# A 32-row kernel written out row by row, with four 64-wide matmul stages on two column halves of the PE array

## The chip, the cores and the metric

The kernel runs on one core of one Trainium2 chip. The time is device microseconds of one execution, the median of several runs. PE is TensorE, DVE VectorE, ACT ScalarE, POOL GpSimd, SP the queue that issues most DMAs.

## The reference

x has 32 rows of 512 codes in 0 to 63; every row also has 512 positions in 0 to 1. Three parts follow one another, and rows don't touch one another.

```python
# 1. field (per row; S = 512 codes, 512 positions, D = 64)
h = gelu(conv1d(onehot(x), w1, b1, 3)); h = gelu(conv1d(h, w2, b2, 2))     # 128, then 64 channels
ctx = sigmoid(conv1d(h, w3, b3, 1))                                        # one gate per code
amps = emb[x] * ctx
for s in range(4):
    z = (pos[None, :] - center[:, None]) / width_s[:, None]
    total += exp(-0.5 * z * z) * cos(phase + 2 * pi * z) * amp * sw[s] ** 2  # 512 x 512
h = total.T @ amps                                                         # 512 x 64
# 2. attention
n = layernorm(h); h = h + sigmoid((n @ qw) @ n.T) @ n
# 3. routed feed-forward, one of 16 experts per block of 256 tokens
n = layernorm(h); f = relu(n @ Wi.T + bi)
for l in range(2): f = relu(f @ (Ws[l] + Wr[l, expert]).T + f + bs[l] + br[l, expert])
h = h + f @ Wo.T + bo
```

## The kernel before

Rows are pipelined: every engine has a `body(i)` that works on several rows at once, written as a fixed order of stages by hand. Row i+4's codes are loaded and compared (`one_hot`), row i+3 goes through conv1 and the gather of its parameters, row i+2 through conv2, the distances and the phases, row i+1 through conv3 and the gate, the sines and squares, row i through its 16 products, the field and the scores, rows i-1 and i-2 through the values and the feed-forward. Queues are in order; semaphores with running counts tie the engines together.

The work of one row, by engine, with its names:

- **POOL**: `phase` (L378, 16 operations of 512 elements, tile wave), `sum_scales` (L388, four pair sums of 1024 elements on prod; L391, one more sum of 512 for the first of them), `sum_experts` (L402, weff), `rstd` (L355, L357), `field_norm` (L366 and L368, xn).
- **DVE**: `product` (L912, 16 products of 512 elements; product 4t+3 completes what the t-th pair sum needs), `wrap` (L863, the shift of 2048 phases), `distances` (L855), `keep_params` (L872), the copies out of PSUM `copy_field` (ft, L920), `queries` (qt, L940), `values` (vt, L946), `bias_out` (ot, L989), the ReLUs (fh, L973 and L981) and the gate (gate_z L882, gate_d L888, embg L898).
- **ACT**: 16 exponentials (env, L444), four tanh (att, L489) for the sigmoid of the scores, GELUs, sines and squares, the gate's exponent (L464). In its order the first tanh stands ahead of the tenth exponential and of the gate's exponent.
- **PE**: `field` (acc, L642/L643, seven fp32 matmuls of 512 positions with 64 output rows), `conv2` (L606, five of these), `value` (L686, four), `ffn_out` (L726, one), `conv3` (L617), `conv1` (L592, bf16), `score` (L675), `ffn_in` (L706), `ffn_layer` (L718, 128x256), the transposes `turn_in` (L556) and `turn_out` (L562). An fp32 matmul shows as two matmul records and two weight loads.

In PE's order a row's second half is: the transposes of xn (`turn_normed`), the second feed-forward layer of the row before, conv2's last two taps, `query`, `ffn_out`, `turn_gate`, then scores and values. In DVE's order behind the last product stand vt, the shift L863, hm, then keep.

Rows -4 to 3 and 26 to 34 of the bodies are written out; rows 4 to 25 run in a hardware loop of two rows a turn (L277), in which the counts waited for are computed in registers. `wait_apart` (L235 to L240) puts two register additions behind some waits there:

```python
        def wait_apart(eng, sem, value):
            eng.wait_ge(sem, value)
            if type(value) is not int:
                eng.reg_add(met[eng.engine], met[eng.engine], 0)
                eng.reg_add(met[eng.engine], met[eng.engine], 0)
```

Of the kernel before, what the change touches and what calls it, by code (L numbers as in the profile page):

```python
# [8 lines left out]
ALU = mybir.AluOpType  # L22
# [4 lines left out]
C1, C2 = 128, 64  # L27
# [6 lines left out]
NBLK = ROUTE // B  # L34
BLK = S // NBLK
# [18 lines left out]
def bass_tower(nc, x, pos, emb, loc, w1e, w1o, b1, w2t, b2, w3t, b3, msw, sw, qw, route, wit, bi,  # L54
               wr, ws, wot, bo, const, out):
    ctx = ExitStack()
    with ctx:
# [21 lines left out]
        b2s = sb("b2s", [C2, 1])  # L79
        w3s = sb("w3s", [C2, T3])  # L80
# [7 lines left out]
        bos = sb("bos", [D, 1])  # L88
# [8 lines left out]
        h2 = sb("h2", [C2, S])  # L97
# [13 lines left out]
        ft = sb("ft", [D, S])  # L111
# [6 lines left out]
        xn = sb("xn", [P, NT, D])  # L118
        xt = sb("xt", [D, S])
        xsum = sb("xsum", [D, 1])  # L120
        qt = sb("qt", [D, S])
        att = [sb(f"att{k}", [P, S]) for k in range(2)]
        vt = sb("vt", [D, S])
# [9 lines left out]
        ot = sb("ot", [D, S])  # L133
# [6 lines left out]
        def bank(name):  # L140
# [88 lines left out]
        late_loads = ((b1s[:], b1), (w2s[:], w2t), (b2s[:], b2), (w3s[:], w3t),  # L229
                      (b3s[:], b3.broadcast_to([P, 1])), (qws[:], qw), (wss[:], ws), (wis[:], wit),  # L230
                      (bis[:], bi), (wos[:], wot), (bos[:], bo))
        LOADED, LOADED_LATE = 16 * len(loads), 16 * len(late_loads)

        met = {}

        def wait_apart(eng, sem, value):
            eng.wait_ge(sem, value)
            if type(value) is not int:
                eng.reg_add(met[eng.engine], met[eng.engine], 0)  # L240
                eng.reg_add(met[eng.engine], met[eng.engine], 0)

        FIRST, LAST = -4, B + 2
        LOOP_FROM, LOOP_TO = 4, B - 6

        class Seq:

            def __init__(self, i, r, inside, g=0):  # L250
                self.i, self.par, self.inside, self.g = i, r, inside, g
                self.r = (r + g) % 2

            def __add__(self, g):
                return Seq(self.i, self.par, self.inside, self.g + g)

            def __sub__(self, g):
                return self + (-g)

            @property  # L260
            def here(self):
                return self.inside or 0 <= self.i + self.g < B

            @property
            def n(self):
                return self.i + self.g

            def count(self, times=1, k=None):

                return self.i * times + (self.g * times + (times if k is None else k))  # L270

        def steps(eng, body):
            met[eng.engine] = eng.alloc_register("met")
            eng.reg_mov(met[eng.engine], 1)
            for i in range(FIRST, LOOP_FROM):
                body(Seq(i, i % 2, False))
            with eng.Fori(LOOP_FROM, LOOP_TO, 2) as j:  # L277
                if eng.engine == mybir.EngineType.Pool:
                    eng.wait_ge(dve_setup, met[eng.engine])
                for k in range(2):  # L280
                    body(Seq(j + k, (LOOP_FROM + k) % 2, True))
            if eng.engine != mybir.EngineType.Pool:
                eng.wait_ge(dve_setup, met[eng.engine])
            for i in range(LOOP_TO, LAST + 1):
                body(Seq(i, i % 2, False))
# [3 lines left out]
        def _(sp):  # L289
# [3 lines left out]
            def load_codes(q):  # L293
                if not q.here:
                    return
                if (q - 1).here:
                    wait_apart(sp, hot_made, (q - 1).count())
                else:
                    sp.wait_ge(pool_setup, 1)
# [4 lines left out]
            def load_positions(q):  # L304
                if not q.here:
                    return
                if (q - 1).here:
                    wait_apart(sp, xd_made, (q - 1).count(NT))
                sp.dma_start(posb[:], pos[bass.ds(q.n, 1), :].broadcast_to([P, S])).then_inc(pos_loaded, 16)

            def load_experts(q):
# [3 lines left out]
                wait_apart(sp, rid_loaded, q.count(16))  # L315
                if (q - 1).here:
                    wait_apart(sp, weff_made, (q - 1).count())
# [4 lines left out]
            def store(q):  # L322
                if not q.here:
                    return
                wait_apart(sp, res_made, q.count())
# [8 lines left out]
            steps(sp, body)  # L334
# [4 lines left out]
        def _(pool):  # L339
            pool.memset(xb[:], -1).then_inc(pool_setup, 1)  # L340
            pool.memset(h1[:], 0.0)
            pool.memset(gate_rows[:], 0.0)
# [730 lines left out]
```

## Time and profile before

| | |
|---|---|
| three runs | 1436.21, 1442.32, 1444.46 us; median 1442.32 |
| profiled execution | span 1436.8 us; the page gives no other time of it |
| PE | 1152.9 us busy, 80% |
| DVE | 1274.2 us, 89% |
| ACT | 914.6 us, 64% |
| POOL | 1241.2 us, 86% |
| mean granted TensorE clock | 0.874 |
| DMA | 30.46 MB, 21 GB/s |

### The profile page before, as it was taken

What the parts mean: (1) busy time and instruction counts of PE and PEld (TensorE: products, weight loads), DVE (VectorE), ACT (ScalarE), POOL (GpSimd) and SP (SyncE); (2) the same over time, 40 slices, a digit from 0 to 9 for tenths busy, and PEclk for the clock granted to TensorE, in tenths of its full rate; (3) what the DMA queues carried; (4) which work ended last, traced back from release to release, by engine and by line L of the source; (5) the groups of instructions that cost most, each with busy time, mean ns of one, the idle gap of its engine ahead of it and who ended that gap; (6) DMA issues with size and microseconds to landing.
All of it is one profiled execution on the core that took longest, in us unless ns stands there. A gap on an engine that the chain in (4) does not pass through costs nothing.

```text
span 1436.8 us, 15310 instructions
## 1 busy us (share of the span) xinstructions
PE 1152.9 (80%) x3554; PEld 391.0 (27%) x3584; DVE 1274.2 (89%) x2068; ACT 914.6 (64%) x1125; POOL 1241.2 (86%) x906
## 2 busy tenths in 40 slices
PE   5388877788888788988788978888787887887796
PEld 1122322222322222322222322222232222222232
DVE  4979999998899998989998998998989999988872
ACT  3767666667566677566677566667657667756631
POOL 5989998989989999898999899998999899998640
PEclk9679989989889988889988998989988889998766
DMA  2000010100000001000000001001000000000000
GB/s 64 23 15 23 26 27 8 27 19 26 26 26 10 23 18 26 26 26 11 22 18 26 26 26 26 7 18 26 26 26 26 7 19 26 19 19 11 12 11 8
DMA packets 37821, 30.46 MB, mean 21 GB/s; under 512 B 20832, under 2 KB 29536, under 8 KB 37792
## 3 DMA queue, kind: packets, MB, share of 16 engines
q1 hardware_dynamic: 36528, 29.76, 7.5%
q10 hardware_dynamic: 1264, 0.38, 0.1%
q8 instruction: 11, 0.18, 0.1%
q14 instruction: 18, 0.15, 0.0%
HBM read 25.93 MB, written 4.19 MB: 21 GB/s over the span
## 4 chain that ended last, share of the span: by engine, by line
DVE 31%; POOL 31%; PE 19%; issue 17%; ACT 1%; DVEq 1%; POOLq 0%; SPq 0%; DMA 0%; ACTq 0%
POOL wave L378 16%; DVE prod L912 15%; POOL prod L388 7%; PE cv L606 6%; POOL rs L357 4%; PE ff L718 3%; DVE wave L863 3%; PE ff L706 2%; DVE keep L872 2%; PE at L675 1%; DVE yn L965 1%; DVE gate_d L888 1%; POOL weff L402 1%; DVE fh L981 1%; DVE ot L989 1%
## 5 line engine op out<-in xcount | busy, mean ns | idle before, releaser
L378 POOL TENSOR_SCALAR wave<-xd,par 128x512 int32<-128x512 f32 x512 | 610.5, 1205 | 9.9 <-DVE xd L855 9.9
L912 DVE SCALAR_TENSOR_TENSOR prod<-wave,keep,env 128x512 f32<-128x512 f32 x512 | 559.9, 1137 | 4.6 <-ACT env L444 4.5
L388 POOL TENSOR_TENSOR prod<-prod 128x1024 f32<-128x1024 f32 x128 | 375.5, 2936 | 99.6 <-DVE prod L912 99.6
L514 ACT ACTIVATE wave<-wave 128x2048 f32<-128x2048 int32 x128 | 243.7, 1906 | 255.5 <-DVE wave L863 255.1
L444 ACT ACTIVATE env<-xd,keep 128x512 f32<-128x512 f32 x512 | 335.5, 710 | 0.4
L643 PE MATMUL acc<-prod,embg 128*64 128x512 f32 x256 | 157.6, 702 | 94.4 <-POOL prod L391 67.5
L863 DVE TENSOR_SCALAR wave<-wave 128x2048 int32<-128x2048 int32 x128 | 197.5, 1544 | 4.6 <-POOL wave L378 4.6
L606 PE MATMUL cv<-h,w2s 128*64 128x512 f32 x320 | 183.8, 714 | 0.0
L686 PE MATMUL fr<-att,xn 128*64 128x512 f32 x256 | 158.2, 729 | 0.0
L489 ACT ACTIVATE att<-at 128x512 f32<-128x512 f32 x128 | 75.7, 591 | 100.5 <-PE at L675 95.3
L675 PE MATMUL at<-qt,xt 64*128 64x512 f32 x256 | 132.3, 638 | 0.0
L981 DVE TENSOR_SCALAR fh<-ff,weff 128x256 f32<-128x256 f32 x128 | 55.9, 477 | 84.1 <-PE ff L718 83.7
L357 POOL TENSOR_TENSOR rs<-ve,mhalf 128x4 f32<-128x4 f32 x64 | 111.4, 1741 | 5.3
L642 PE MATMUL acc<-prod,embg 128*64 128x512 f32 x192 | 112.1, 668 | 0.4 <-POOL prod L388 0.4
L592 PE MATMUL cv<-hot,w 128*128 128x512 bf16 (+1 forms) x354 | 104.4, 402 | 8.8 <-issue 6.3
L643 PEld LDWEIGHTS acc<-prod,embg 128*64 128x64 f32 x256 | 35.8, 151 | 184.9 <-issue 164.4
L718 PE MATMUL ff<-fh,weff 128*128 128x256 f32 x256 | 77.4, 430 | 3.8 <-DVE fh L973 2.8
L606 PEld LDWEIGHTS cv<-h,w2s 128*64 128x64 f32 x320 | 46.3, 163 | 124.1 <-issue 123.9
L855 DVE TENSOR_SCALAR xd<-posb,cen 128x512 f32<-128x512 f32 x128 | 72.7, 571 | 0.0
L686 PEld LDWEIGHTS fr<-att,xn 128*64 128x64 f32 x256 | 36.9, 165 | 111.7 <-issue 68.5
L472 ACT ACTIVATE xt<-at 64x512 f32<-64x512 f32 x32 | 18.9, 590 | 73.6 <-PE at L556 73.6
L520 ACT ACTIVATE xd<-xd 128x2048 f32<-128x2048 f32 x32 | 61.1, 1908 | 5.5 <-DVE wave L863 4.0
(94 smaller groups left out, 1424.3 us busy)
## 6 DMA issues: line engine op xcount, KB each, us to landing
wex<-in_wr SPq DMA_DIRECT2D x64, 129.0 KB, 2.1
xb<-in_x SPq DMA_DIRECT2D x64, 128.0 KB, 3.0
posb<-in_pos SPq DMA_DIRECT2D x32, 256.0 KB, 3.1
out_h<-res SPq DMA_DIRECT2D x32, 128.0 KB, 2.6
rid<-in_route SPq DMA_DIRECT2D x32, 0.0 KB
w2s<-in_w2t ACTq DMA_DIRECT2D x1, 160.0 KB, 2.3
wss<-in_ws ACTq DMA_DIRECT2D x1, 129.0 KB, 3.4
w1f<-in_w1e SPq DMA_DIRECT2D x1, 128.0 KB, 2.5
```

Of the source, the lines that this page charges most:

```text
L357: pool.tensor_tensor(rs[:], ve[:], mhalf[:], ALU.pow).then_inc(done, 1)
L378: last = pool.tensor_scalar(wave[q.r][:, t, s, :].bitcast(I32), xd[q.r][:, t, :], par[q.r][:, t, INV + s:INV + s + 1], par[q.r][:, t, PHI: ...
L388: pool.tensor_tensor(prod[t][:, 0:2, :], prod[t][:, 0:2, :], prod[t][:, 2:4, :], ALU.add).then_inc(pair_summed, 1)
L444: act.activation(env[u % NENV][:], xd[q.r][:, t, :], ACT.Exp, scale=keep[:, t, NHALF + s:NHALF + s + 1]).then_inc(env_made, 1)
L514: act.activation(w, w.bitcast(I32), ACT.Sin, scale=TURN).then_inc(sin_done, 1)
L606: last = pe.matmul(cv[1][0:C2, :], w2s[:, c, :], h1[:, c:c + S], start=(c == 0), stop=(c == T2 - 1))
L643: pe.matmul(acc[0:D, :], embg[:, t, :], prod[t][:, 0, :], start=(t == 0), stop=(t == NT - 1)).then_inc(field_done, 1)
L675: pe.matmul(at[t % 2][:], xt[:, t * P:(t + 1) * P], qt[:], start=True, stop=True).then_inc(scored, 1)
L686: pe.matmul(fr[0:D, :], xn[:, t, :], att[t % 2][:], start=(t == 0), stop=(t == NT - 1)).then_inc(valued, 1)
L718: last = pe.matmul(ff[:, m * BLK:(m + 1) * BLK], weff[:, m, l * HID:(l + 1) * HID], fh[:, m * BLK:(m + 1) * BLK], start=True, stop=True)
L863: dve.tensor_scalar(w, w, 8, None, ALU.logical_shift_left).then_inc(phase_wrapped, 1)
L912: dve.scalar_tensor_tensor(out=prod[t][:, s, :], in0=wave[q.r][:, t, s, :], scalar=keep[:, t, AMP + s:AMP + s + 1], in1=env[u % NENV][:], ...
```

## The change

The loop, its registers and `wait_apart` are gone (plain `wait_ge` stands in its place); all 39 bodies are written out, and counts are constants. conv2, field, value and ffn_out issue, for each matmul of 512 positions, two of 256: positions 0 to 255 into PSUM partitions 0 to 63, positions 256 to 511 into partitions 64 to 127. The tiles that follow (h2, ft, vt, ot, and b2s, bos, xsum) become 128 partitions of half the width. conv3 takes its input from 128 partitions, with weights that are zero for the other half, as two matmuls of 256. ft, vt and ot are transposed by two 128x128 transposes instead of four of 64 rows. xn is written twice, side by side, so that its transpose fills both halves of the partitions of xt and the sum of xt stands in both.

```diff
-            with eng.Fori(LOOP_FROM, LOOP_TO, 2) as j:
...
+        def steps(body):
+            for n in range(FIRST, LAST + 1):
+                body(Row(n))
 
-        late_loads = (..., (b2s[:], b2), (w3s[:], w3t), ..., (bos[:], bo))
+        late_loads = (..., (b2s[0:C2, :], b2), (b2s[C2:P, :], b2), (w3s[0:C2, 0, :], w3t), (w3s[C2:P, 1, :], w3t),
+                      ..., (bos[0:D, :], bo), (bos[D:P, :], bo))
 
 POOL field_norm
-                pool.tensor_tensor(xn[:], hs[:], mean, ALU.subtract).then_inc(xn_centered, 1)
+                pool.tensor_tensor(xc[:], hs[:], mean, ALU.subtract).then_inc(xn_centered, 1)
                 pool.wait_ge(xn_centered, q.count())
-                pool.tensor_tensor(xn[:], xn[:], rs1[:].unsqueeze(2).broadcast_to([P, NT, D]), ALU.mult).then_inc(xn_made, 1)
+                once = xc[:].unsqueeze(2).broadcast_to([P, NT, 2, D])
+                scale = rs1[:].unsqueeze(2).unsqueeze(3).broadcast_to([P, NT, 2, D])
+                pool.tensor_tensor(xn[:], once, scale, ALU.mult).then_inc(xn_made, 1)
 
 PE conv2 (field, value and ffn_out alike)
-                    last = pe.matmul(cv[1][0:C2, :], w2s[:, c, :], h1[:, c:c + S], start=(c == 0), stop=(c == T2 - 1))
+                    for h in range(2):
+                        last = pe.matmul(cv[1][h * C2:(h + 1) * C2, 0:HALF], w2s[:, c, :],
+                                         h1[:, c + h * HALF:c + (h + 1) * HALF], start=(c == 0), stop=(c == T2 - 1))
 
 PE conv3
-                pe.matmul(cv[2][0:T3, :], w3s[:], h2[:], start=True, stop=True).then_inc(conv3_done, 1)
+                for h in range(2):
+                    last = pe.matmul(cv[2][0:T3, h * HALF:(h + 1) * HALF], w3s[:, h, :], h2[:], start=True, stop=True)
+                last.then_inc(conv3_done, 1)
 
 PE turn_out
-                for t in range(NT):
-                    last = pe.transpose(dst[:, t * D:(t + 1) * D], src[:, t * P:(t + 1) * P], ident[0:D, 0:D])
+                for j in range(2):
+                    last = pe.transpose(dst[:, j * P:(j + 1) * P], src[:, j * P:(j + 1) * P], ident)
 
 DVE
-                dve.tensor_copy(ft[:], acc[0:D, :]).then_inc(ft_made, 1)
+                dve.tensor_copy(ft[:], acc[:, 0:HALF]).then_inc(ft_made, 1)
-                dve.tensor_scalar(vt[:], fr[0:D, :], xsum[:, 0:1], 0.5, ALU.add, ALU.mult).then_inc(vt_made, 1)
+                dve.tensor_scalar(vt[:], fr[:, 0:HALF], xsum[:, 0:1], 0.5, ALU.add, ALU.mult).then_inc(vt_made, 1)
-                dve.tensor_scalar(ot[:], ff[0:D, :], bos[:, 0:1], None, ALU.add).then_inc(ot_made, 1)
+                dve.tensor_scalar(ot[:], ff[:, 0:HALF], bos[:, 0:1], None, ALU.add).then_inc(ot_made, 1)
```

PE, from conv3 to the first values of a row; x2 is two instructions of the program, each an fp32 matmul. Before:

```order
L617 MATMUL cv<-h,w3s 3x512
L556 MATMUL at<-cst,xn 64x128 x4
L718 MATMUL ff<-fh,weff 128x256 x2
L606 MATMUL cv<-h,w2s 64x512 x2
L664 MATMUL at<-xt,qws 64x512
L726 MATMUL ff<-fh,wos 64x512
L627 MATMUL cv<-cst,gate_rows 128x3 x12
L675 MATMUL at<-qt,xt 128x512 x2
L686 MATMUL fr<-att,xn 64x512
```

The same place in the changed kernel:

```order
L586 MATMUL cv<-h,w3s 3x256 x2
L522 MATMUL at<-cst,xn 128x128 x4
L696 MATMUL ff<-fh,weff 128x256 x2
L573 MATMUL cv<-h,w2s 64x256 x4
L639 MATMUL at<-xt,qws 64x512
L705 MATMUL ff<-fh,wos 64x256 x2
L597 MATMUL cv<-cst,gate_rows 128x3 x12
L650 MATMUL at<-qt,xt 128x512 x2
L662 MATMUL fr<-att,xn 64x256 x2
```

No stage has moved; the tiled ones are twice as many instructions of half the width.

POOL, from the phases ahead of the field's norm to xn, in the loop of before (ISA and REGISTER_ALU rows are the loop's register work):

```order
L378 TENSOR_SCALAR wave<-xd,par 128x512 x4
L238 REGISTER_ALU
L240 ISA
L355 TENSOR_SCALAR ve<-mv 128x4
L357 TENSOR_TENSOR rs<-ve,mhalf 128x4
L240 ISA x2
L366 TENSOR_TENSOR xn<-hs,mv 128x256
L368 TENSOR_TENSOR xn<-xn,rs 128x256
```

and in the changed kernel:

```order
L338 TENSOR_SCALAR wave<-xd,par 128x512 x8
L313 TENSOR_SCALAR ve<-mv 128x4
L315 TENSOR_TENSOR rs<-ve,mhalf 128x4
L324 TENSOR_TENSOR xc<-hs,mv 128x256
L328 TENSOR_TENSOR xn<-xc,rs 128x512
```

The register rows have gone, and the second operation on xn writes 512 elements instead of 256.

## Rows read from the trace of the kernel before

**Rows 1.** The page, part 1: busy us, share of the span, instructions.

```profile
PE 1152.9 (80%) x3554; PEld 391.0 (27%) x3584; DVE 1274.2 (89%) x2068; ACT 914.6 (64%) x1125; POOL 1241.2 (86%) x906
```

**Rows 2.** Timeline of POOL, an undisturbed row: start us, us, instruction, [idle before <-releaser].

```profile
1215.01 2.80 POOL L388 TENSOR_TENSOR prod<-prod 128x1024 f32<-128x1024 f32 x1 [0.63 <-DVE prod L912]
1219.77 4.11 POOL L388 TENSOR_TENSOR prod<-prod 128x1024 f32<-128x1024 f32 x1 [1.95 <-DVE prod L912]
1223.84 1.28 POOL L402 TENSOR_TENSOR weff<-wex,wss 128x516 f32<-128x516 f32 x1
...
1265.53 1.28 POOL L402 TENSOR_TENSOR weff<-wex,wss 128x516 f32<-128x516 f32 x1
```

**Rows 3.** Timeline of DVE, the end of the same row.

```profile
1212.10 0.73 DVE L989 TENSOR_SCALAR ot<-ff,bos 64x512 f32<-64x512 f32 x1
...
1219.61 0.73 DVE L946 TENSOR_SCALAR vt<-fr,xsum 64x512 f32<-64x512 f32 x1
1220.28 1.21 DVE L863 TENSOR_SCALAR wave<-wave 128x2048 int32<-128x2048 int32 x1
...
1221.74 2.32 DVE L872 COPY keep<-par 128x320 f32<-128x320 f32 x1
```

**Rows 4.** Timeline of POOL: the first weff, and the one 29 rows later.

```profile
111.91 1.26 POOL L402 TENSOR_TENSOR weff<-wex,wss 128x516 f32<-128x516 f32 x1
...
1350.71 2.17 POOL L402 TENSOR_TENSOR weff<-wex,wss 128x516 f32<-128x516 f32 x1
```

**Rows 5.** Timelines of POOL, then DVE, where a long row begins (796).

```profile
780.03 2.35 POOL L388 TENSOR_TENSOR prod<-prod 128x1024 f32<-128x1024 f32 x1
...
793.60 2.61 POOL L388 TENSOR_TENSOR prod<-prod 128x1024 f32<-128x1024 f32 x1 [1.95 <-DVE prod L912]
796.17 2.17 POOL L402 TENSOR_TENSOR weff<-wex,wss 128x516 f32<-128x516 f32 x1
...
780.22 2.18 DVE L888 TENSOR_SCALAR gate_d<-gate_e 128x4 f32<-128x4 f32 x1 [0.64 <-ACT gate_e L464]
...
794.11 3.19 DVE L863 TENSOR_SCALAR wave<-wave 128x2048 int32<-128x2048 int32 x1
```

**Rows 6.** Timeline of PE: undisturbed row, then the row ahead of a long one.

```profile
1240.57 1.93 PE L606 MATMUL cv<-h,w2s 128*64 128x512 f32 x4
...
1245.27 1.98 PE L675 MATMUL at<-qt,xt 64*128 64x512 f32 x4
...
772.30 2.48 PE L606 MATMUL cv<-h,w2s 128*64 128x512 f32 x4
...
777.56 1.98 PE L675 MATMUL at<-qt,xt 64*128 64x512 f32 x4
```

**Rows 7.** Groups by form (busy us, mean ns); single lines of POOL (ns min/median/max).

```profile
L606 PE MATMUL cv<-h,w2s 128*64 128x512 f32 x320 | 183.8, 714 | 0.0
...
L718 PE MATMUL ff<-fh,weff 128*128 128x256 f32 x256 | 77.4, 430 | 3.8 <-DVE fh L973 2.8 <-DVE fh L981 1.0
...
L981 DVE TENSOR_SCALAR fh<-ff,weff 128x256 f32<-128x256 f32 x128 | 55.9, 477 | 84.1 <-PE ff L718 83.7
...
L391 POOL TENSOR_TENSOR prod<-prod x32: 1263/1336/1606, 62.9 to 1374.3; 128x512 f32<-128x512 f32 x32
...
L368 POOL TENSOR_TENSOR xn<-xn,rs x32: 612/613/1073, 85.3 to 1400.8; 128x256 f32<-128x256 f32 x32
```

**Rows 8.** Chain that ended last, in order of time, last two rows.

```profile
1378.02 1.90 PE fr L686 x2
...
1387.23 2.09 PE fr L686 x4
...
1411.47 2.83 PE fr L686 x6
...
1430.49 1.98 PE ff L726 x2
```

**Rows 9.** Busy us by stretch: length, PE, PEld, DVE, ACT, POOL, PE clock.

```profile
1370.00:1385.00 15.00, 15.00 (x28) 4.77 (x27) 14.97 (x19) 6.72 (x12) 8.82 (x4) 0.50 0.00 0
```

More of the change, by code:

```diff
@@ L254, in __add__, with __init__ @@
+        class Row:
+            def __init__(self, n):
+                self.n, self.r, self.here = n, n % 2, 0 <= n < B
             def __add__(self, g):
-                return Seq(self.i, self.par, self.inside, self.g + g)
+                return Row(self.n + g)
             def __sub__(self, g):
[L258 to L266, printed above, removed]
@@ L268, in count @@
-            def count(self, times=1, k=None):
[L270 to L276, printed above, removed]
-            with eng.Fori(LOOP_FROM, LOOP_TO, 2) as j:
[L278 to L285, printed above, removed]
+                return Row(self.n - g)
@@ L342, in _ @@
             pool.memset(gate_rows[:], 0.0)
+            pool.memset(w3s[:], 0.0)
             pool.memset(mhalf[:], -0.5).then_inc(pool_setup, 1)
@@ L641, in field @@
                     pe.wait_ge(pair_summed, q.count(NT, t + 1))
-                    pe.matmul(acc[0:D, :], embg[:, t, :], prod[t][:, 1, :], start=False, stop=False)
-                pe.matmul(acc[0:D, :], embg[:, t, :], prod[t][:, 0, :], start=(t == 0), stop=(t == NT - 1)).then_inc(field_done, 1)
+                    for h in range(2):
+                        pe.matmul(acc[h * D:(h + 1) * D, 0:HALF], embg[:, t, :], prod[t][:, 1, h * HALF:(h + 1) * HALF],
+                                  start=False, stop=False)
+                for h in range(2):
+                    last = pe.matmul(acc[h * D:(h + 1) * D, 0:HALF], embg[:, t, :], prod[t][:, 0, h * HALF:(h + 1) * HALF],
+                                     start=(t == 0), stop=(t == NT - 1))
+                last.then_inc(field_done, 1)
             def turn_field(q):
@@ L674, in score @@
                     pe.wait_ge(att_made, (q - 1).count(NT))
[L675 removed]
+                pe.matmul(at[t % 2][:], xt[0:D, t * P:(t + 1) * P], qt[:], start=True, stop=True).then_inc(scored, 1)
             def value(q, t):
@@ L685, in value @@
                 pe.wait_ge(att_made, q.count(NT, t + 1))
-                pe.matmul(fr[0:D, :], xn[:, t, :], att[t % 2][:], start=(t == 0), stop=(t == NT - 1)).then_inc(valued, 1)
+                for h in range(2):
+                    last = pe.matmul(fr[h * D:(h + 1) * D, 0:HALF], xn[:, t, 0, :], att[t % 2][:, h * HALF:(h + 1) * HALF],
+                                     start=(t == 0), stop=(t == NT - 1))
+                last.then_inc(valued, 1)
             def turn_values(q):
@@ L725, in ffn_out @@
                 pe.wait_ge(layer_relu, q.count(NL))
-                pe.matmul(ff[0:D, :], wos[:], fh[:], start=True, stop=True).then_inc(fout_done, 1)
+                for h in range(2):
+                    last = pe.matmul(ff[h * D:(h + 1) * D, 0:HALF], wos[:], fh[:, h * HALF:(h + 1) * HALF],
+                                     start=True, stop=True)
+                last.then_inc(fout_done, 1)
             def turn_result(q):
@@ L763, in body @@
                 value(i, 1)
-            gather(Seq(-3, 1, False, 3))
-            steps(pe, body)
+            gather(Row(0))
+            steps(body)
         @block.vector
```

111 lines of the change are left out of this document (54 added, 57 removed).

## The prediction

> **What bounds the kernel now.** I read the busy times first, then the timelines of POOL and DVE over one undisturbed row, then the starts of the rows, then PE.
>
> The page says that DVE is busy 89% of the span, POOL 86% and PE 80% [rows 1]. So PE is not the fullest engine, although the change works mostly on PE. The shares don't say that DVE and POOL hinder one another; the timelines do. In the row that ends at 1223.84, DVE's copy into keep takes 2.32 us [rows 3], an operation on 320 elements, and it ends at 1224.06, 0.18 us behind POOL's last pair sum (1219.77 + 4.11) [rows 2]. The reader is to see one engine standing still while the other runs. The same sum of POOL takes 4.11 us here and 2.61 us at 793.60, where DVE's shift of the wave (L863) takes 3.19 us in place of 1.21 [rows 2, 3, 5]. Whichever of the two gets in first is undisturbed, and the other waits it out. Operations of DVE that read PSUM (ot, vt) keep their 0.73 us beside POOL's sums [rows 3]. A row is therefore about the sum of POOL's work and of DVE's work that uses SBUF twice; 2.6 us of POOL's idle time (0.63 and 1.95) is spent waiting for products which DVE was kept from making [rows 2].
>
> This is what the Trainium skill says, SBUF — State Buffer, "Who interferes with whom": DVE and GpSimd share one port pair, held exclusively for an instruction. The trace agrees with its 2.32 us.
>
> How long is a row? POOL adds the expert weights (weff) once in each. From the first at 111.91 to 1350.71 are 29 rows [rows 4]: 1238.8 / 29 = 42.72 us. An undisturbed one outside the loop takes 1265.53 - 1223.84 = 41.69 us [rows 2]. By the starts of weff in POOL's timeline, ten of the 29 rows are long: their weff takes 2.17 us, as at 796.17 [rows 5], and they last 44.26 us on average, the other nineteen 41.91. So the ten long rows cost 10 x 2.35 = 23.5 us, and the loop about 0.2 us for each of its ordinary rows.
>
> What makes a long row is decided in the one before. There the gate's exponent is late: gate_d starts at 780.22, after POOL's first pair sum (780.03), and waits it out for 2.18 us [rows 5]. DVE is then behind, and the last pair sum starts with L863 too late to get in before it. The gate's exponent comes behind the first tanh on ACT, which follows the first score on PE. In the undisturbed row scores begin 1245.27 - 1240.57 = 4.70 us after conv2's last two taps, in that one 777.56 - 772.30 = 5.26 us, and the taps took 2.48 in place of 1.93 us, since PE was at its lower clock [rows 6].
>
> **The change, part by part.**
> 1. *Four stages on PE.* Seven matmuls of 512 positions for the field, five for conv2, four for the values, one for the output: 17 in a row. Each is two records; four records take 1.93 us [rows 6], so one matmul 0.95 us net of overlap. As two of 256 on different column halves they cost 0.95 again if they run one after the other, and 0.48 if side by side. No row of before shows a matmul in the second half, so both ends stay. I take 0.48: the 256-wide L718 takes 430 ns a record against 714 for L606 [rows 7], so half the width does halve the streaming, and nothing in their data ties the halves together. The Trainium skill, TensorE: Matmul & The Clock Gate, Part 3, says the same of column groups; by its 2.38 times for three of them, two would give an estimated 0.5 us. PE loses 17 x 0.47 = 8 us a row, nearly all of it beside DVE and POOL. What counts is that the first score comes 3 x 0.47 = 1.4 us earlier behind the normalised turn (two taps and the output matmul). gate_d missed its place by 0.2 us in the row before a long one (780.22 against 780.03) [rows 5], so this margin should remove most long rows. I take seven of ten: 7 x 2.35 = -16.4 us. Ends: none gone (0), all gone (-23.5).
> 2. *xn is written twice over.* POOL's second operation makes 512 elements instead of 256. It took 0.61 us [rows 7]; a two-input operation on 512 takes 1.26 to 1.34 (L391) [rows 7]. That is +0.66 us on POOL and on the shared port, with nothing to hide it: 29 x 0.66 = +19.1 us. Ends: the difference of the minima (0.65) and of L391's median (0.72), so 18.9 to 20.9. The turn of xn loads 128 columns of weights instead of 64; I put that at 0.1 to 0.2 us in front of the second layer's ReLU, where DVE waits but POOL's wave operations keep the port used: 0.
> 3. *ft, vt, ot from 64x512 to 128x256.* DVE's fh of 128x256 takes 477 ns [rows 7], vt and ot 0.73 us [rows 3]: -0.26 us each. ot is hidden, since the product behind it waits for POOL anyway; ft is hidden by POOL's wave operation that blocks xd. vt is not: POOL's last sum waits for L863, which follows vt. So -0.26 us a row, 29 x 0.26 = -7.5 us. It also brings L863 in 0.26 us earlier, on the good side of that race. If the cover of ot went (POOL waiting there), it too would give 0.26.
> 4. *The loop and its register operations.* Ordinary rows go from 41.91 to the 41.69 of the row outside: 0.2 x 22 rows in the loop, cut by the share of long ones: -3 us. Ends 0 and -5. The whole program must now be fetched as it runs, but the last nine rows already are written out, and they show no slower pace [rows 2].
> 5. *gelu2, the turns, w3s.* ACT's gelu2 gets shorter, conv3's two halves cost as one, the turns of ft, vt and ot are two instead of four; a few more loads and a memset run before the first row. Beside other work: 0.
> 6. *The last row and a half*, where PE is on the chain. Row 30: values of 1.90 us, twice, and 2.09 [rows 8] halve by 2.9, of which I keep 2.5, since DVE's products follow. Row 31: 2.83 and 1.98 [rows 8] halve by 2.4, one more pair of values and one output matmul of about 1 us each by 1.0. Four results of 0.26 on DVE give 1.0, xn takes back 0.8. Together -6. Ends -3 and -8.
>
> Sum: -16.4 + 19.1 - 7.5 - 3 - 6 = -13.8 us. Span 1436.8 - 13.8 = 1423.0 us. The page has no time but the span; the median of the three runs is 1442.3, 5.5 above it, so 1428.5, rounded to 1428 us. About 0.5% (7 us) is what a measurement can tell from no change.
>
> **Rivals.**
> - *A, slower: PE falls to its lower clock oftener.* The row that speaks for it: from 1370 to 1385 PE was busy all 15 us and yet was granted 0.50 [rows 9]. There two records take 1.90 us [rows 8], where four took 1.93 in the undisturbed row [rows 6]: what stands between xn and the first score takes twice as long, and the gain of 1.4 us is gone. The change takes 8 of PE's 36 us a row away (1152.9 / 32) and leaves it idler. If 15 rows are long instead of three, that adds 12 x 2.35 = 28 us: 1456. It decides from about six long rows (1435.5). Against it: a tiled stage at the lower clock still takes no longer than the untiled one at the higher. Chance 0.24. The Trainium skill, TensorE: Matmul & The Clock Gate, Part 1, says that an idle PE is throttled to half rate; by that rule this case would be the likelier.
> - *B, slower: the halves don't run side by side*, so the change doesn't do what it says. Then part 1 gives 0, the drain 0, the rest stays: +19.1 - 7.5 - 3 = +8.6, or 1451. For it: nothing in the trace shows a pair in parallel. Chance 0.12.
> - *C, faster: every long row goes and ot's 0.26 is exposed too.* 7 more from part 1, 7 more from ot: 1414. For it: POOL idles 2.6 us a row waiting for DVE [rows 2]. Chance 0.15.
> - *D, the gains and xn cancel*: four or five long rows remain and the drain gives 3: 1438. Chance 0.09.
>
> **How the numbers follow.** The forecast has 0.40; its own range is 1418 to 1437. D is within the bound. Faster: 0.9 of the forecast's 0.40, all of C, and a little of D, 0.53. Slower: A's 0.24 less a fifth, and most of B's 0.12: 0.30. The rest, 0.17, is the same. The range leaves out the better part of C's good end and the upper end of A: 1408 to 1460.
>
> **What would show it.** Right: tiled matmuls start in pairs, four records of conv2 (now eight) take about 1.0 us at 2.4 GHz; xn's second operation takes 1.27; vt 0.48; POOL's last sum 3.85; at most three or four weffs of 2.17 us; undisturbed rows near 42.1 us. Wrong: rows of 44 us as many as before or more, with the first score late and a granted clock below 0.85 (A); conv2 unchanged (B); undisturbed rows well above 42.4 us, which would mean that more than xn was added to the shared port.

## The result, and the profile after

| | before | after |
|---|---|---|
| median (lowest to highest) of four executions each | 1442.14 us (1436.21 to 1444.46) | 1386.11 us (1379.18 to 1396.86) |
| ratio, 95% interval | | 0.9621 (0.9566 to 0.9675) |
| span of the profiled execution | 1436.8 us | 1384.9 us |
| mean granted TensorE clock | 0.874 | 0.751 |

The changed kernel is 3.8% faster, 56 us. The prediction said 14 us and a range down to 1408: right sign, a quarter of the size, and the result lies outside the range.

The page of the changed kernel, parts 1 and 4. PE and DVE have become less busy [rows 1], and POOL, at 93%, more:

```profile
PE 1017.7 (73%) x4514; PEld 437.5 (32%) x4544; DVE 1171.4 (85%) x2068; ACT 912.3 (66%) x1125; POOL 1285.9 (93%) x907
...
POOL 83%; issue 10%; PE 4%; DVE 3%; SPq 0%; POOLq 0%; DMA 0%; ACT 0%; DVEq 0%; ACTq 0%
```

Where the time went is read from the weffs, one a row. Timeline of POOL, the first and the one 29 rows later, as in [rows 4]:

```profile
109.41 2.17 POOL L362 TENSOR_TENSOR weff<-wex,wss 128x516 f32<-128x516 f32 x1
...
1299.90 1.28 POOL L362 TENSOR_TENSOR weff<-wex,wss 128x516 f32<-128x516 f32 x1
```

29 rows now take 1190.5 us, before 1238.8: 48.3 of the 51.9 us of span. The start gives 2.5 (109.41 for 111.91) and what follows the thirtieth weff 1.1 (85.0 for 86.1). Of the 29 rows only the first is long (43.7 us, weff 2.17). The other 28 take 40.8 to 41.0 us; the ordinary rows of before take 41.9 on average, and only one of the nineteen is as short (40.9).

One row of the changed kernel, timeline of POOL:

```profile
562.90 1.27 POOL L362 TENSOR_TENSOR weff<-wex,wss 128x516 f32<-128x516 f32 x1
...
574.21 1.86 POOL L315 TENSOR_TENSOR rs<-ve,mhalf 128x4 f32<-128x4 f32 x1
...
576.92 1.04 POOL L328 TENSOR_TENSOR xn<-xc,rs 128x512 f32<-128x512 f32 x1
577.94 13.21 POOL L338 TENSOR_SCALAR wave<-xd,par 128x512 int32<-128x512 f32 x8
591.12 2.78 POOL L348 TENSOR_TENSOR prod<-prod 128x1024 f32<-128x1024 f32 x1
593.98 1.60 POOL L351 TENSOR_TENSOR prod<-prod 128x512 f32<-128x512 f32 x1
595.53 8.41 POOL L348 TENSOR_TENSOR prod<-prod 128x1024 f32<-128x1024 f32 x3
603.90 1.27 POOL L362 TENSOR_TENSOR weff<-wex,wss 128x516 f32<-128x516 f32 x1
```

and the same stretch of the undisturbed row of before:

```profile
1239.02 10.25 POOL L378 TENSOR_SCALAR wave<-xd,par 128x512 int32<-128x512 f32 x8
1249.24 2.78 POOL L388 TENSOR_TENSOR prod<-prod 128x1024 f32<-128x1024 f32 x1
...
1253.39 2.79 POOL L388 TENSOR_TENSOR prod<-prod 128x1024 f32<-128x1024 f32 x1
1256.82 2.80 POOL L388 TENSOR_TENSOR prod<-prod 128x1024 f32<-128x1024 f32 x1 [0.63 <-DVE prod L912]
1261.57 4.01 POOL L388 TENSOR_TENSOR prod<-prod 128x1024 f32<-128x1024 f32 x1 [1.96 <-DVE prod L912]
```

The two stretches show a trade. The first sum now starts 28.2 us into the row (591.12 - 562.90), before 25.4 (1249.24 - 1223.84): the eight waves take 3 us longer. From the first sum to the next weff it is 12.8 us, before 16.3: no idle time stands there, where there was 2.6 us, and the last three pair sums take 8.4 us, where they took 9.6 (2.79 + 2.80 + 4.01). Timeline of DVE in the next row, which has the same times:

```profile
624.42 1.39 DVE L896 SCALAR_TENSOR_TENSOR prod<-wave,keep,env 128x512 f32<-128x512 f32 x2
...
625.82 1.39 DVE L896 SCALAR_TENSOR_TENSOR prod<-wave,keep,env 128x512 f32<-128x512 f32 x2
...
628.32 0.41 DVE L882 TENSOR_TENSOR embg<-keep,gate 128x256 f32<-128x256 f32 x1
...
633.43 3.70 DVE L896 SCALAR_TENSOR_TENSOR prod<-wave,keep,env 128x512 f32<-128x512 f32 x2 [0.73 <-ACT env L404]
639.59 0.48 DVE L930 TENSOR_SCALAR vt<-fr,xsum 128x256 f32<-128x256 f32 x1 [2.47 <-PE fr L662]
```

and one wave of POOL in the same row:

```profile
624.36 3.50 POOL L338 TENSOR_SCALAR wave<-xd,par 128x512 int32<-128x512 f32 x1
```

Four products (624.42 to 627.2) run at 0.7 us each, with only gate_z (0.15 us) between the second and the third, while that wave of POOL stands still. Fourteen of the 16 have started before the first sum at 632.13; in the row of before shown above it was ten. DVE then has 2.47 us to spare ahead of vt. I call this the **short form** of a row. POOL is busy 1171.3 of the 1191 us from 109 to 1300, so POOL has hardly any idle time left. But standing still counts as busy, and so this does not say that less work on POOL would make the row shorter; e8 and e18 below try that.

### The profile page after: what moved, and what is told of

Read it like the earlier page. It is cut to its first block, busy times and chain, and to the rows that moved or that the text cites. A ratio compares the mean times of both kernels' runs of the same rounds, so it can differ in the third digit from the quotient of the medians.

```text
span 1384.9 us, 15008 instructions
## 1 busy us (share of the span) xinstructions
PE 1017.7 (73%) x4514; PEld 437.5 (32%) x4544; DVE 1171.4 (85%) x2068; ACT 912.3 (66%) x1125; POOL 1285.9 (93%) x907
## 4 chain that ended last, share of the span: by engine, by line
POOL 83%; issue 10%; PE 4%; DVE 3%; SPq 0%; POOLq 0%; DMA 0%; ACT 0%; DVEq 0%; ACTq 0%
POOL wave L338 48%; POOL prod L348 20%; POOL rs L315 5%; POOL prod L351 3%; POOL weff L362 3%; POOL ve L313 2%; POOL xc L324 1%; DVE prod L896 1%; PE ff L696 1%; PE at L650 1%; POOL xn L328 1%; PE ff L684 0%; PE cv L558 0%; PE fr L662 0%; DVE gate_d L872 0%
## 5 line engine op out<-in xcount | busy, mean ns | idle before, releaser
L338 POOL TENSOR_SCALAR wave<-xd,par 128x512 int32<-128x512 f32 x512 | 671.7, 1326 | 9.8 <-DVE xd L839 9.8
L896 DVE SCALAR_TENSOR_TENSOR prod<-wave,keep,env 128x512 f32<-128x512 f32 x512 | 499.5, 1015 | 21.8 <-ACT env L404 21.8
L348 POOL TENSOR_TENSOR prod<-prod 128x1024 f32<-128x1024 f32 x128 | 356.3, 2801 | 15.3 <-DVE prod L896 15.3
L847 DVE TENSOR_SCALAR wave<-wave 128x2048 int32<-128x2048 int32 x128 | 217.7, 1702 | 1.3 <-POOL wave L338 1.3
L616 PE MATMUL acc<-prod,embg 128*64 128x256 f32 x512 | 95.8, 457 | 162.7 <-POOL prod L351 162.3
L650 PE MATMUL at<-qt,xt 64*128 64x512 f32 x256 | 179.4, 835 | 16.0 <-DVE qt L924 16.0
L573 PE MATMUL cv<-h,w2s 128*64 128x256 f32 x640 | 121.9, 530 | 0.0
L662 PE MATMUL fr<-att,xn 128*64 128x256 f32 x512 | 121.9, 595 | 0.0
L516 PE MATMUL ff<-cst,yn 128*64 128x128 f32 x128 | 21.3, 292 | 101.1 <-DVE yn L949 101.1
L650 PEld LDWEIGHTS at<-qt,xt 64*128 64x128 f32 x256 | 57.0, 246 | 83.7 <-issue 56.5
```

What stands on the lines that cost most here:

```text
L338: last = pool.tensor_scalar(wave[q.r][:, t, s, :].bitcast(I32), xd[q.r][:, t, :], par[q.r][:, t, INV + s:INV + s + 1], par[q.r][:, t, PHI: ...
L348: pool.tensor_tensor(prod[t][:, 0:2, :], prod[t][:, 0:2, :], prod[t][:, 2:4, :], ALU.add).then_inc(pair_summed, 1)
L573: last = pe.matmul(cv[1][h * C2:(h + 1) * C2, 0:HALF], w2s[:, c, :], h1[:, c + h * HALF:c + (h + 1) * HALF], start=(c == 0), stop=(c == T2 ...
L616: last = pe.matmul(acc[h * D:(h + 1) * D, 0:HALF], embg[:, t, :], prod[t][:, 0, h * HALF:(h + 1) * HALF], start=(t == 0), stop=(t == NT - 1))
L650: pe.matmul(at[t % 2][:], xt[0:D, t * P:(t + 1) * P], qt[:], start=True, stop=True).then_inc(scored, 1)
L662: last = pe.matmul(fr[h * D:(h + 1) * D, 0:HALF], xn[:, t, 0, :], att[t % 2][:, h * HALF:(h + 1) * HALF], start=(t == 0), stop=(t == NT - 1))
```

## The experiments

A row is called long where its weff takes 2.17 us. The 29 rows are those of [rows 4]. Each median is of four or more executions, and each ratio is to runs of the kernel before on the same chip. Long rows and row lengths are those of the one profiled execution, which is not always near the median: it is the fastest of e1, e2 and e9, and the slowest of e6, e7, e11, e12 and e15.

| run | median us | ratio (95%) | long of 29 | mean row us |
|---|---|---|---|---|
| before | 1442.1 | | 10 | 42.72 |
| after | 1386.1 | 0.962 (0.957 to 0.968) | 1 | 41.05 |
| e1_unroll | 1428.9 | 0.993 (0.989 to 0.996) | 8 | 42.27 |
| e2_loop | 1426.9 | 0.991 (0.988 to 0.994) | 21 | 42.34 |
| e3_wide_results | 1430.9 | 0.993 (0.989 to 0.996) | 29 | 42.70 |
| e4_serial_halves | 1389.8 | 0.964 (0.959 to 0.968) | 6 | 41.36 |
| e5_wide_vt | 1388.8 | 0.961 (0.955 to 0.967) | 6 | 41.37 |
| e6_wide_ot | 1390.4 | 0.962 (0.959 to 0.965) | 8 | 41.48 |
| e7_wide_ft | 1429.2 | 0.988 (0.984 to 0.992) | 29 | 42.67 |
| e8_five_slots | 1413.5 | 0.979 (0.976 to 0.982) | 20 | 42.07 |
| e9_ft_wide_from_row_12 | 1405.8 | 0.976 (0.969 to 0.983) | 17 | 41.80 |
| e10_one_delay | 1391.4 | 0.965 (0.958 to 0.971) | 4 | 41.36 |
| e11_ft_wide_held_sum | 1421.7 | 0.984 (0.978 to 0.990) | 29 | 42.39 |
| e12_five_slots_held_sum | 1411.8 | 0.976 (0.970 to 0.982) | 22 | 42.30 |
| e13_ft_wide_small_op | 1403.6 | 0.976 (0.970 to 0.982) | 12 | 41.87 |
| e14_loop_on_others | 1423.3 | 0.988 (0.983 to 0.993) | 26 | 42.54 |
| e15_loop_on_dve_pool | 1399.2 | 0.972 (0.967 to 0.976) | 13 | 41.83 |
| e16_xn_written_again | 1448.5 | 1.006 (1.004 to 1.009) | 29 | 43.31 |
| e17_vt_ot_wide | 1401.3 | | 6 | 41.37 |
| e18_xc_on_vectore | 1384.3 | 0.967 (0.959 to 0.975) | 16 | 41.10 |

**Which part of the change carries it.** e1 is the kernel before with its bodies written out, nothing else; e2 is the changed kernel with the loop and `wait_apart` put back; e3 has ft, vt and ot 512 elements wide again; e4 issues one column half after the other.

```diff
 e3                                                   (vt and ot alike)
-                dve.tensor_copy(ft[:], acc[:, 0:HALF])
+                dve.tensor_copy(ft[:], acc[:, 0:HALF].unsqueeze(1).broadcast_to([P, 2, HALF]))
 e4                                                   (conv2; field alike)
-                for c in taps:
-                    for h in range(2):
+                for h in range(2):
+                    for c in taps:
```

> Only the loop is undone: the kernel before with its 39 bodies written out, wide operations and single matmuls as before. Theory P (the gain comes from PE's halves, which bring products and gate forward): the written-out rows of before still held long rows, so this stays near 1438 us, 1432 to 1442, with rows of 41.7 and 44 us mixed. Rival L (the loop's register work cost more than the 0.2 us a row I gave it): near 1405 us or below, all rows about 41.7 us. Rival V (DVE's narrow results): as P.

> The changed kernel with the loop, its register counts and its register additions put back. Theory P: the halves carry the gain, so 1388 to 1395 us, and POOL stays without waits, rows 41.1 to 41.4 us. Rival L: most of the gain is gone, above 1415 us, with long rows back. Rival V: as P.

> The changed kernel with ft, vt and ot written from 128x512 elements again (the 256 columns are read twice over), so that these three take about 0.73 us instead of 0.48; PE works as in the changed kernel. Theory P: DVE has room once it is ahead, so 1386 to 1392 us. Rival V (the 0.26 us of vt ahead of the shift decides who gets the port): rows of 44 us come back, above 1405 us. Rival L: as P.

> The changed kernel with the two halves one after the other where a stage has several matmuls: conv2 issues all its taps of one half, then those of the other, and the field both products of one half, then of the other. Five of 17 taps and six of seven field matmuls lose most of their overlap, values and output keep it; DVE and POOL have the same instructions. Theory P: conv2 takes 1.9 us for two taps again, the first score comes 0.9 us later, part of the gain goes: 1392 to 1412 us. If PE's speed does not matter at all (rivals L and V): 1384 to 1390 us.

Neither the loop's removal (e1) nor the rest of the change (e2) gives more than 1% alone; together they give 3.8%. A sum of terms does not do that. And e3 keeps PE's column halves, yet stands where e1 does, which has none. Its rows also carry the 0.43 us more for xn, so PE's saving gives nothing that shows beyond that cost. e1 lies in neither range that was expected of it, and e2 and e3 refute theory P, by which the halves carry the gain.

e4 said less than it was meant to. Eight conv2 records of the changed kernel take 1.08 us where four took 1.93 [rows 6], and in e4 it is no different (timelines of PE, after and then e4):

```profile
620.54 1.08 PE L573 MATMUL cv<-h,w2s 128*64 128x256 f32 x8
```

```profile
629.87 1.09 PE L573 MATMUL cv<-h,w2s 128*64 128x256 f32 x8
```

The halves still ran side by side although one is issued behind the other. So no run shows the short form without PE's gain, and whether that gain is needed for it stays open. e4's expectation of 1392 to 1412 us if PE's speed matters was therefore not put to the test.

**Which of the three results.** e5, e6 and e7 are e3's edit for vt, ot and ft alone, e17 for vt and ot together.

> The changed kernel with vt alone 512 elements wide (+0.26 us a row on VectorE). Theory G (a gate of time: VectorE has slack in the 41.0 us rows, and the loss of 45 us with all three results wide comes only once embg and the last products no longer fall ahead of GpSimd's sums): in the changed kernel vt is followed by VectorE work beside GpSimd's last sum, and 2.5 us of idle stand ahead of it, so 1386 to 1392 us. Rival S (each wide result costs its share, the loss adds up): a third of 45 us, 1397 to 1405 us.

> The changed kernel with ot alone 512 elements wide. ot stands among the products, ahead of the last five. Theory G: the last products end 0.26 us later, still ahead of the sum that wants them, 1386 to 1392 us. Rival S: 1397 to 1405 us.

> The changed kernel with ft alone 512 elements wide. ft stands ahead of the first products and of embg. Theory G: embg falls 0.26 us later, still 3.5 us ahead of the first sum (it starts 24.4 us into the row, the sum 28.2), 1386 to 1392 us; if one of the three tips the rows over, it is this one, as it is the only one ahead of embg. Rival S: 1397 to 1405 us.

> The changed kernel with vt and ot both 512 elements wide and ft narrow. If of the three results ft alone decides which form the rows take: 1386 to 1393 us, beside 1431 us with all three wide. If what counts is VectorE's total of work in a row (0.53 us more here, 0.27 us with ft alone): 1429 us or more.

ft alone does what all three do: 1429, where e7's expectation said at most 1405. e3's rival V had forecast that time, but by vt, which is the wrong one of the three. vt alone and ot alone cost nothing that shows. e17's four executions went from 1383.0 to 1421.8 us, too wide for a ratio, and its median lies in neither range expected. The profiled one (1392.9) enters the short form at its seventh row and keeps it, with 0.53 us more of DVE's work a row than the changed kernel, twice what e7 adds. So DVE's total of work doesn't rule out the form, and ft's place counts more than its size; how often e17 finds the form, and whether vt and ot together put it at risk, is open. The chain of e7 has turned round:

```profile
DVE 49%; POOL 17%; issue 16%; PE 15%; ACT 2%; ACTq 0%; DMA 0%; SPq 0%; POOLq 0%; DVEq 0%
```

**Does the form hold by itself?** e9 widens ft from row 12 on, e10 puts two more multiplications ahead of xn in row 12 alone.

```diff
 e9
+                if q.n < 12:
+                    dve.tensor_copy(ft[:, 0, :], acc[:, 0:HALF]).then_inc(ft_made, 1)
+                else:
+                    dve.tensor_copy(ft[:], twice(acc)).then_inc(ft_made, 1)
 e10
+                if q.n == 12:
+                    for k in range(2):
+                        pool.tensor_tensor(xs[k][:], once, scale, ALU.mult)
```

> The changed kernel, with ft narrow in rows 0 to 11 and 512 elements wide in the rows after. Theory H (the two row lengths, 41.0 us and 42.6 us, are both self-holding: whichever the rows have fallen into they keep, and ft's width only keeps them from entering the short one): the short rows go on after row 12, 1386 to 1393 us. Rival R (ft's width decides in each row by itself): some 18 rows of 42.65 in place of 41.0, 1410 to 1420 us.

> The changed kernel with two extra multiplications of 512 elements on GpSimd (about 2.1 us, into spare memory) ahead of xn, in row 12 alone. Theory H (self-holding): the one delay throws the rows into the 42.6 us form, and they keep it: 17 rows by 1.6 us and the 2 us, 1410 to 1418 us. Rival R (each row decides by itself): 2 us and at most one or two long rows, 1388 to 1392 us.

My theory H fell in both: 1405.8 us lies above its 1386 to 1393 for e9 and just below the 1410 to 1420 of its rival, and 1391.4 below its 1410 to 1418 for e10. After the one delay (at 580.1) three weffs show what follows, timeline of POOL:

```profile
608.44 2.18 POOL L366 TENSOR_TENSOR weff<-wex,wss 128x516 f32<-128x516 f32 x1
...
652.02 2.17 POOL L366 TENSOR_TENSOR weff<-wex,wss 128x516 f32<-128x516 f32 x1
...
695.13 1.28 POOL L366 TENSOR_TENSOR weff<-wex,wss 128x516 f32<-128x516 f32 x1
```

Two long rows, then short ones to the end: with ft narrow the short form draws the rows back. In e9 they are short up to the first wide ft and long from then on. The last narrow row and the first wide one, POOL:

```profile
532.78 1.86 POOL L315 TENSOR_TENSOR rs<-ve,mhalf 128x4 f32<-128x4 f32 x1
...
536.50 13.20 POOL L338 TENSOR_SCALAR wave<-xd,par 128x512 int32<-128x512 f32 x8
549.66 2.77 POOL L348 TENSOR_TENSOR prod<-prod 128x1024 f32<-128x1024 f32 x1
...
562.43 1.27 POOL L362 TENSOR_TENSOR weff<-wex,wss 128x516 f32<-128x516 f32 x1
...
573.62 1.37 POOL L315 TENSOR_TENSOR rs<-ve,mhalf 128x4 f32<-128x4 f32 x1
...
589.08 2.77 POOL L348 TENSOR_TENSOR prod<-prod 128x1024 f32<-128x1024 f32 x1
...
601.98 2.18 POOL L362 TENSOR_TENSOR weff<-wex,wss 128x516 f32<-128x516 f32 x1
605.36 0.33 POOL L313 TENSOR_SCALAR ve<-mv 128x4 f32<-128x4 f32 x1 [1.21 <-DVE mv L797]
```

and DVE:

```profile
532.55 1.22 DVE L850 TENSOR_SCALAR wave<-wave 128x2048 int32<-128x2048 int32 x1
...
573.74 1.21 DVE L850 TENSOR_SCALAR wave<-wave 128x2048 int32<-128x2048 int32 x1
...
588.79 10.80 DVE L899 SCALAR_TENSOR_TENSOR prod<-wave,keep,env 128x512 f32<-128x512 f32 x5
...
599.91 3.19 DVE L850 TENSOR_SCALAR wave<-wave 128x2048 int32<-128x2048 int32 x1
```

Narrow ft: DVE's shift starts at 532.55, ahead of rs at 532.78, and rs takes 1.86 us. Wide ft: the shift comes at 573.74, behind rs at 573.62, and rs takes 1.37. POOL is ahead by that, its waves are done sooner, and the first sum starts 26.6 us into the row and not 28.2. That looks like a gain, and the row is in fact only 39.5 us. But the last products now fall among the sums: five of them take 10.80 us. DVE reaches its second shift late (3.19 us beside the last sum), weff meets it (2.18), and ve then waits 1.21 us for DVE. The next row's rs and xn come 2 us later in it, and it takes 41.65 us. The two rows together (81.2 us) are still 0.7 us shorter than two short ones; the loss is in those that follow, first 41.7 to 42.3 us, later 42.4 to 42.9. **Here an engine that gets ahead loses it again, and more, in the rows behind.**

This order tips the rows over in e9, but it does not mark the form. In the kernel before rs starts 0.22 us behind the shift in 27 of the 29 rows, as in the short form. And in e7 it does so in 14 of the 29, all of them long. One such row of e7, POOL and then DVE:

```profile
636.70 1.87 POOL L315 TENSOR_TENSOR rs<-ve,mhalf 128x4 f32<-128x4 f32 x1
...
640.97 10.27 POOL L338 TENSOR_SCALAR wave<-xd,par 128x512 int32<-128x512 f32 x8
651.21 2.78 POOL L348 TENSOR_TENSOR prod<-prod 128x1024 f32<-128x1024 f32 x1
...
665.83 2.18 POOL L362 TENSOR_TENSOR weff<-wex,wss 128x516 f32<-128x516 f32 x1
...
636.48 1.21 DVE L850 TENSOR_SCALAR wave<-wave 128x2048 int32<-128x2048 int32 x1
```

What marks it is how many of the 16 products have started before the first sum; here ten. Counted in the timelines of the changed kernel and of e2 to e18, 18 profiled executions with 29 rows each: in all 243 rows with 13 or more, the weff that closes the row is short, and in all 279 with 12 or fewer it is long. (The kernel before and e1 have no row with 13, and all of theirs with 10 or 11 close with a short weff.) That is a count and no experiment, but it fits what the rows show: products left over run among the sums, and the shift behind them meets the last sum and weff.

**More work on POOL makes it faster.** If that order is what tips the rows, then with ft wide a small operation ahead of rs should bring the short form back (e13).

```diff
+                pool.tensor_scalar(spare[:, i.n + 4, :], mhalf[:], 1.0, LN_EPS, ALU.mult, ALU.add)
                 rstd(i, mv1, ve1, rs1, aggr1, var1, rstd1)
```

> ft wide in all rows, as in e7, and one more GpSimd instruction of 128x4 (0.25 us, into spare memory) ahead of ve and rs of the field. Theory O (the order of two instructions decides): with ft wide, GpSimd's rs starts 0.1 us ahead of VectorE's wrap, takes 1.4 us in place of 1.9, GpSimd gets one wave ahead, its first sum comes 1.5 us earlier, and the last four products each wait for a sum; 0.25 us more work on GpSimd puts rs behind the wrap again, so more work is faster: 1388 to 1400 us. Rival W (the amount of work decides): 1429 us as in e7, or 1430 to 1437 us.

It does for 17 of the 29 rows: 1403.6 us where e7 took 1429.2, with work added on both engines. The range asked for was missed by 4 us, since the form is held less well. Timelines of POOL and then of DVE, a short row:

```profile
291.37 0.20 POOL L372 TENSOR_SCALAR spare<-mhalf 128x4 f32<-128x4 f32 x1
...
291.98 1.87 POOL L316 TENSOR_TENSOR rs<-ve,mhalf 128x4 f32<-128x4 f32 x1
...
291.77 1.21 DVE L852 TENSOR_SCALAR wave<-wave 128x2048 int32<-128x2048 int32 x1
```

rs is behind the shift again (291.98 and 291.77) and takes 1.87 us. But it is so in six rows, too, that close with a long weff. So 0.2 us of delay on POOL brings the short form back in part; that it does so by this order alone is not shown, since the same delay was not tried at another place.

**Less work on POOL.** e8 writes 320 elements of xn and not 512; e12 is e8, and e11 is e7, with the first sum held until embg is done; e18 lets DVE make xc in its idle time; e16 makes xn's multiplication twice in every row.

```diff
 e8
+                pool.tensor_tensor(xn[:, 0:NT, :], xc[:], scale, ALU.mult)
+                pool.tensor_tensor(xn[:, NT:NT + 1, :], xc[:, 0:1, :], scale[:, 0:1, :], ALU.mult).then_inc(xn_made, 1)
 e11, e12 (sum_scales)
+                if t == 0:
+                    pool.wait_ge(embg_made, q.count())
 e18 (pool's instruction moved)
+                dve.tensor_tensor(xc[:], hs[:], mean, ALU.subtract).then_inc(xn_centered, 1)
 e16
+                pool.tensor_tensor(xs[:], once, scale, ALU.mult)
```

> The changed kernel with xn written as five slots of 64 (256 elements and 64) where the change writes eight (512): each slot pair of neighbours serves as the doubled operand of a transpose, so GpSimd writes 320 elements in place of 512. If GpSimd is the bound of the 41.0 us rows, its 0.2 to 0.4 us less goes straight into the row, 6 to 12 us less than the changed kernel: 1374 to 1380 us. If VectorE or the order of the contention decides, 1384 to 1390 us. A second small GpSimd instruction could take the gain back: 1386 us.

> Five slots of xn, and GpSimd's first sum waits for embg. With five slots alone the rows went 40.1, 43.2, 42.9 us, and in the short one the first sum came 2.7 us earlier than in the changed kernel, ahead of embg. If holding it back keeps the order of the 41.0 us rows, GpSimd's 0.15 to 0.4 us a row less shows: 1374 to 1385 us, faster than the changed kernel. If not, 1400 to 1414 us.

> ft wide in all rows, and GpSimd's first sum of a row waits for embg too. In the 42.6 us rows embg starts 0.5 us after that sum and takes 2.57 us in place of 0.41. If this collision is what keeps the products late, the wait costs GpSimd 1 us and gives VectorE 2.1 us back: rows of 41.0 to 42.0 us, 1388 to 1412 us. If the lateness comes from the second pair of fh alone (it follows GpSimd's xn by way of TensorE's order), the rows stay at 42.6 or grow: 1428 to 1440 us.

> The changed kernel with xc (the centered tokens, 0.6 us of GpSimd and 0.1 us between) made by VectorE in the 1.5 us in which it waits ahead of fh. GpSimd is busy through all of the 41.0 us rows, so 0.7 us a row less there makes 1365 to 1372 us, the fastest of all, if the rest of the row moves up with it and keeps its order (xn, and so the second pair of fh, would come 0.7 us earlier too). If GpSimd's first sum gets ahead of the products as with five slots, the rows fall into the long form: 1405 to 1430 us.

> The changed kernel with xn's multiplication made a second time into spare memory in every row, 1.0 us more on GpSimd behind xn. If GpSimd bounds the short rows and the order holds: 32 rows by 1.0 us, 1416 to 1422 us. If GpSimd had slack: 1386 to 1395 us. If the order breaks, up to 1440 us.

e8 is 27 us slower than the change although it has less to do. A row of it, POOL and then DVE:

```profile
578.39 1.27 POOL L362 TENSOR_TENSOR weff<-wex,wss 128x516 f32<-128x516 f32 x1
...
603.86 2.78 POOL L348 TENSOR_TENSOR prod<-prod 128x1024 f32<-128x1024 f32 x1
...
604.36 2.57 DVE L882 TENSOR_TENSOR embg<-keep,gate 128x256 f32<-128x256 f32 x1
```

The first sum starts 25.5 us into the row and embg 0.5 us behind it, for 2.57 us and not 0.41. This row takes 40.1 us, the two behind it 43.2 and 42.9. No expectation of e8 had that; the slowest said 1390. The hold takes that collision away, and it is not enough: e12 and e8 are equal, and the profiled execution of e11 has all rows still long. Its median is 7.5 us below e7's, but the intervals of the two ratios overlap. e18 is the same picture in its simplest form, though its work is moved to DVE and not saved. It alternates 39.4 and 42.4 us for much of the run, mean 41.1, and comes out equal to the changed kernel (1384.3 and 1386.1), outside both ranges expected. What POOL gains in one row it gives back in the next. e16 shows the other side: 1 us more on POOL pushes all rows into the long form, 43.3 us, and with it the whole change is 0.6% slower than the kernel before. The form costs more here than the work: 32 rows by 1.0 us would be 1418 us, and it took 1448.5, above all that was expected.

**Where the loop does its harm.** e14 has the loop on SP, ACT and PE, e15 on DVE and POOL.

> The changed kernel with the loop and its register work put back on SyncE, ScalarE and TensorE, and VectorE and GpSimd written out. If the loop spoils the short rows by its work between the instructions of VectorE and GpSimd: 1386 to 1395 us here. If by TensorE's or ScalarE's lateness: 1420 to 1428 us, as with the loop on all engines (1427).

> The other half: the loop and its register work on VectorE and GpSimd alone. 1420 to 1428 us if it is these two that spoil the short rows, 1386 to 1395 us if not.

e14 came out where it was expected if TensorE's or ScalarE's lateness does the harm (1420 to 1428), e15 4 us above the range in which DVE and POOL do none. Groups of weff (ns min/median/max) in e14, then in e15:

```profile
L398 POOL TENSOR_TENSOR weff<-wex,wss x32: 1189/2176/2181, 110.4 to 1393.3; 128x516 f32<-128x516 f32 x32
```

```profile
L398 POOL TENSOR_TENSOR weff<-wex,wss x32: 1191/1275/2179, 110.2 to 1374.1; 128x516 f32<-128x516 f32 x32
```

On the three other engines it costs nearly all of the 41 us of e2, 37 (26 long rows), on DVE and POOL 13 (13 long rows). Which of the three it is was not tried; PE, which sits between xn and fh, is the one I would suspect.

## Why the prediction was wrong, point by point

- **What bounds.** Shown right: DVE and POOL hinder one another, and weff's 2.17 us marks the long rows. Wrong was the sentence "A row is therefore about the sum of POOL's work and of DVE's work that uses SBUF twice". The idle time, the waves' length and the last sum's are no fixed costs: they depend on what meets what, and both forms of the row have about the same work in them. What marks a long row was read rightly for the kernel before: of the eleven rows that close with a long weff, ten have embg 2.8 us or more behind the first sum, and no other row has. It is no mark for the changed kernel's runs: in e7 embg is 0.49 us behind in 16 rows, as in ordinary rows of before, and all close with a long weff.
- **Step 1, PE.** "If side by side" holds: 1.08 us for eight records, 1.0 forecast. Nine of ten long rows went, I said seven. But two sizes were off. PE's busy time fell by 4.2 us a row and not 8 (1152.9 - 1017.7 us in 32 rows). And the first score comes 4.0 us behind conv2's last taps (620.54), 0.7 us earlier than the 4.70 of [rows 6] and not 1.4; it now waits for DVE's qt for a part of that:

```profile
624.55 1.98 PE L650 MATMUL at<-qt,xt 64*128 64x512 f32 x4 [0.51 <-DVE qt L924]
```

  Nor is an earlier score shown to be the cause: e3 and e7 have the same matmuls on PE and 29 long rows.
- **Step 2, xn.** Mis-sized. The group of xn in the changed kernel:

```profile
L328 POOL TENSOR_TENSOR xn<-xc,rs x32: 1040/1041/1042, 84.1 to 1344.8; 128x512 f32<-128x512 f32 x32
```

  1.04 us, 1.27 forecast by the nearest row L391: +0.43 over the 0.61 of [rows 7] and not +0.66, 12 us and not 19.
- **Step 3, the narrow results: the step that failed.** vt was given -7.5 us and ft "hidden: 0". It is the other way round. vt is worth nothing that shows (e5). The shift behind it stands still beside POOL's sum anyway; it takes 2.74 us in the changed kernel, and in e5, with vt 0.27 us longer, so much less (timeline of DVE in e5):

```profile
689.95 2.46 DVE L850 TENSOR_SCALAR wave<-wave 128x2048 int32<-128x2048 int32 x1
```

  ft is worth 43 us (1429.2 - 1386.1), not by a path that it makes shorter but by the form that the rows take. The first wide ft of e9 shows how it tips them: rs gets in ahead of the shift, and the products are late for the sums. What holds all rows of e7 in the long form, though rs is behind the shift again in 14 of them, is open. I had looked at what waits for ft, not at which instruction of the other engine it lets in first.
- **Step 4, the loop.** -3 forecast; alone it gave 11 to 13 us (e1), with ordinary rows of 41.7 us as step 4 said and eight long ones for ten. With the narrow ft it is the difference between 1426.9 (e2) and 1386.1.
- **Ordinary rows** were forecast near 42.1 us, and are 41.0. This and the long rows are the 48 us.
- **Step 6, the end.** -6 forecast, -1.1 found. Busy time by stretch, of before and then of after (length, PE, PEld, DVE, ACT, POOL, clock):

```profile
1351.00:1437.00 86.00, 65.16 (x153) 23.93 (x151) 46.81 (x109) 27.16 (x38) 26.01 (x22) 0.69 0.05 13
```

```profile
1300.00:1385.00 85.00, 61.84 (x180) 25.38 (x180) 42.91 (x107) 25.12 (x37) 26.31 (x22) 0.60 0.05 13
```

  PE is busy 3.3 us less there, with a clock of 0.60 for 0.69. That fits a lower clock taking back part of the halves' gain; no run separates the two.
- **Rival A** had its condition fulfilled, the granted clock fell from 0.87 to 0.75, below the 0.85 I had named as its mark, and yet it is far from the result. The Trainium skill, TensorE: Matmul & The Clock Gate, Part 1, speaks of the half rate of an idle PE, and the trace agrees with a lower clock on a PE that is busy 73% and not 80%, though e7 was granted less (0.711) with PE busy 78%. In the short form the lower clock did not reach the bound: from 109 to 1300 POOL waited for other engines 3.2 us in all, and never for PE. DVE did wait for PE, 2.47 us ahead of vt in a row; what an earlier vt would be worth was not tried. **B** is out by the 1.08 us. **C** named ot as the exposed one and the full removal of long rows; the latter nearly came, ot costs nothing (e6). **D** was 1438 on record, while four or five long rows and 3 us less of drain add up to 1434 to 1436; neither is near. No case had rows of 41 us, and none had the terms act on one another.

## What to carry to other kernels

Where two engines hinder each other on a shared resource and the work repeats, look for forms of the period: list the period's length row by row, the two or three instructions that change their duration, and how far one engine has come when the other starts its next block, before costing an edit in microseconds. An edit then is worth what form it leads to, not what it saves. 0.27 us on one copy was worth 43 us here, and two edits that took work from the busiest engine gave nothing or cost 27 us. Test such an edit in both directions, also with an operation added; a time that moves by 40 us for a quarter of a microsecond is fragile, and has to be taken again after every small edit.

## What the runs showed of the hardware

- Matmuls on different column halves overlap even where two of one half are issued ahead of the other's: 1.09 us for eight fp32 records in e4, 1.08 in the order of the change.
- Products of DVE issued close behind one another kept POOL's wave standing: 3.50 us for one operation whose shortest takes 0.77 us, while four products took 0.7 us each. The Trainium skill, SBUF — State Buffer, "Who interferes with whom", tells of an exclusive hold for an instruction; here POOL got no turn over four.
- An fp32 multiplication with broadcast operands writes 512 elements in 1.04 us on POOL, a sum of two plain operands as wide takes 1.26 to 1.34 us [rows 7]. Whether the operation or the operands make the difference was not tried.
